# Cached keys and queries turned by block copies and 32x32 transposes instead of TensorE transposes, in an attention kernel on one core

**Profiler page.** How to read it: one execution, slowest core, us unless ns; L and a number is a source line. 1 busy time by engine, 2 the same in 40 slices (tenths; PEclk the granted TensorE clock), 3 DMA queues, 4 the chain that set the end, 5 groups by cost and what they waited for, 6 DMA issues and landing times.

```text
span 1165.1 us, 20371 instructions
## 1 busy us (share of the span) xinstructions
PE 1129.3 (97%) x6720; PEld 991.0 (85%) x6720; DVE 931.3 (80%) x2680; ACT 751.3 (64%) x2144; POOL 645.5 (55%) x765
## 2 busy tenths in 40 slices
PE   5789999999999999999999999999999999999997
PEld 2678888888888888888988888888888888888885
DVE  8787787877878788887878778787787878888774
ACT  3476676766766676665766667676676667666563
POOL 7565465555655556555655556555565555655541
PEclk9899999999999999999999999999999999999999
DMA  5120120211112012021021212021011201201100
GB/s 198 55 91 19 37 73 19 91 37 27 65 37 89 21 37 73 19 91 37 19 73 37 73 38 73 20 91 37 25 67 38 87 24 37 73 19 46 55 19 28
DMA packets 15625, 61.07 MB, mean 52 GB/s; under 512 B 1824, under 2 KB 2464, under 8 KB 13600
## 3 DMA queue, kind: packets, MB, share of 16 engines
q0 software_dynamic: 9216, 33.56, 9.2%
q1 hardware_dynamic: 6304, 26.21, 6.3%
HBM read 57.67 MB, written 2.10 MB: 51 GB/s over the span
## 4 chain that ended last, share of the span: by engine, by line
PE 90%; DVE 6%; ACT 1%; issue 1%; ACTq 0%
PE score_ps L369 17%; PE proj_ps L297 13%; PE proj_ps L299 13%; PE proj_ps L298 13%; PE turn_ps L383 10%; PE o_ps L297 7%; PE o_ps L298 6%; PE o_ps L299 6%; PE score_ps L345 2%; PE turn_ps L359 2%; DVE pt_lo L688 1%; DVE wo_lo L254 1%; DVE wqkv_lo L254 1%; PE score_ps L350 1%; PE turn_ps L426 0%
## 5 line engine op out<-in xcount | busy, mean ns | idle before, releaser
L943 POOL TENSOR_SCALAR probs<-probs,row_inv 128x640 f32<-128x640 f32 x256 | 207.7, 814 | 258.8 <-DVE row_inv L710 258.7
L528 ACT ACTIVATE probs<-probs,row_bias,inv_rms 128x640 f32<-128x640 f32 x256 | 235.3, 919 | 86.4 <-DVE row_bias L705 85.7
L523 ACT ACTIVATE pt_hi<-turn_ps 128x512 fp32r<-128x512 f32 x320 | 188.7, 591 | 154.7 <-PE turn_ps L383 154.7
L688 DVE TENSOR_TENSOR pt_lo<-turn_ps,pt_hi 128x512 fp32r<-128x512 f32 x320 | 218.1, 686 | 59.8 <-ACT pt_hi L523 54.7
L698 DVE CUSTOM_DVE_ANT_0 probs<-score_ps,mask 128x640 f32<-128x640 f32 x256 | 208.8, 816 | 8.0 <-PE score_ps L369 1.3
L297 PE MATMUL proj_ps<-wqkv_hi,xt_hi 128*128 128x256 f32 (+1 forms) x512 | 179.4, 350 | 7.1 <-DVE xt_lo L802 7.1
L383 PE MATMUL turn_ps<-const,probs 128*128 128x128 f32 x1280 | 181.5, 272 | 1.5 <-POOL probs L943 1.2
L299 PE MATMUL proj_ps<-wqkv_hi,xt_lo 128*128 128x256 f32 (+1 forms) x512 | 173.7, 339 | 0.0
L298 PE MATMUL proj_ps<-wqkv_lo,xt_hi 128*128 128x256 f32 (+1 forms) x512 | 172.3, 336 | 0.0
L383 PEld LDWEIGHTS turn_ps<-const,probs 128*128 128x128 f32 x1280 | 152.9, 140 | 20.6 <-POOL probs L943 1.4
L297 PE MATMUL o_ps<-pt_hi,v_hi 128*128 128x512 f32 x320 | 132.9, 415 | 7.8 <-DVE pt_lo L688 7.8
(11 more groups left out here) (108 smaller groups left out, 2379.7 us busy)
## 6 DMA issues: line engine op xcount, KB each, us to landing
w_raw<-w_qkv SPq DMA_DIRECT2D x7, 1536.0 KB, 6.5
w_raw<-w_o SPq DMA_DIRECT2D x8, 1024.0 KB, 4.9
out<-acc SPq DMA_DIRECT2D x8, 256.0 KB, 2.0
probs<-x_t SPq DMA_DIRECT2D x2, 512.0 KB, 5.1
probs<-x_t SPq DMA_DIRECT2D x1, 1024.0 KB, 10.8
w_raw<-w_qkv SPq DMA_DIRECT2D x1, 1024.0 KB, 13.9
kv_raw<-kv,rows_now POOLq DMA_INDIRECT x64, 4.4
w_raw<-w_qkv SPq DMA_DIRECT2D x1, 512.0 KB, 7.2
```

What stands on the lines that cost most here:

```text
L523: nc.scalar.activation(pt_hi[:, (s.at + k) % 2, :], turn_ps[:, k % 2, :], ACT.Copy).then_inc(p_hi, 1)
L528: nc.scalar.activation(row, row, ACT.Exp, bias=row_bias[:, s.slot, h:h + 1], scale=inv_rms[:, s.slot, h:h + 1], accum_out=row_sum[:, s.slo ...
L688: nc.vector.tensor_tensor(pt_lo[:, slot, :], turn_ps[:, k % 2, :], pt_hi[:, slot, :].bitcast(F32), ALU.subtract).then_inc(p_lo, 1)
L943: nc.gpsimd.tensor_scalar(row, row, row_inv[:, s.slot, h:h + 1], 1.0, ALU.mult, ALU.mult).then_inc(p_scaled, 1)
```

**Old kernel.**

| what | before |
|---|---|
| median of 3 runs | 1166.95 us (1166.19 to 1167.83) |
| the profiled execution: its own time, span | 1166.86 us, 1165.1 us |
| busy: TensorE, VectorE, ScalarE, GpSimd | 97%, 80%, 64%, 55% |
| granted TensorE clock, mean | 0.993 of full speed |
| chain that ended last: TensorE, VectorE, ScalarE | 90%, 6%, 1% |
| GpSimd's sum of the rotated queries, L938 | 1294 ns, 64 times |
| DMA `out<-acc`, issue to landing | 2.0 us (median) |
| DMA packets, mean rate | 15625, 52 GB/s |

**Computes.**

```python
x = x + einsum('bnr,bor->bno', einsum('bni,bri->bnr', x, B[ids]), A[ids])
q, k, v = x @ Wq.T, x @ Wk.T, x @ Wv.T            # split into heads
q, k = rope(rmsnorm(q, q_w), pos), rope(rmsnorm(k, k_w), pos)
k_all = concat([k_cache[block_table], k]); v_all = concat([v_cache[block_table], v])
scores = where(valid, q @ k_all.T * SCALE, -1e30) # 128 queries x 640 keys, for each head
out = x + (softmax(scores) @ v_all) @ Wo.T
```

**Patch.** Cached keys and queries are no longer transposed on TensorE. For each, SyncE issues 16 copies from SBUF to SBUF, each of 32 partitions x 4 runs of 32 numbers, which put every 32x32 block of the 128x128 blocks into its mirrored place; then one VectorE instruction transposes all 32x32 blocks of a 128x512 tile within their places. Keys go from `kv_raw` to `key_blocks` (the tile `lora_bt`, reused) to `key_turned` (`lora_at`, reused), queries from `q_cos` to `q_sin` and back to `q_cos`. The high and low parts are then split off from SBUF and not from PSUM; the low part of the cached keys moves from VectorE to GpSimd. New keys stay with TensorE. The weight loads of SyncE move into its body, between these copies. The orders of the bodies of TensorE, ScalarE, VectorE and GpSimd change; of these, TensorE's is shown whole and the beginning of VectorE's.

```diff
+        key_blocks = lora_bt[:].rearrange("p c n -> p (c n)")
...
+        key_turned = lora_at
...
-            for g in range(HK):
-                if g:
-                    wait_weights(sp, g - 1, PIECES)
-                    sp.dma_start(w_raw[:], w_qkv[g]).then_inc(w_loaded, 16)
-                wait_weights(sp, g, IN_PIECES)
-                sp.dma_start(w_raw[:, 0:REP * HID], w_o[g]).then_inc(w_loaded, 16)
+            def move_blocks(s):
+
+                sp.wait_ge(gathered[s.slot], gather_count(s))
+                if s.at == 0:
+                    sp.wait_ge(down_done, 2)
+                else:
+                    sp.wait_ge(blocks_turned, s.count(1, 0))
+                for j in range(P // 32):
+                    for a in range(P // 32):
+                        sp.dma_start(key_blocks[32 * j:32 * j + 32, :].rearrange("p (q a c) -> p q a c", q=KT, a=P // 32)[:, :, a, :],
+                                     kv_raw[32 * a:32 * a + 32, s.slot, 0:KT, 32 * j:32 * j + 32]).then_inc(blocks_moved, 16)
+
+            def move_queries(s):
+
+                sp.wait_ge(q_ready, s.count(1, 1))
+                q = q_cos[:].rearrange("p h d -> p (h d)").rearrange("p (h j c) -> p h j c", h=REP, c=32)
+                blocks = q_sin[:].rearrange("p h d -> p (h d)").rearrange("p (h a x) -> p h a x", h=REP, x=32)
+                for j in range(P // 32):
+                    for a in range(P // 32):
+                        sp.dma_start(blocks[32 * j:32 * j + 32, :, a, :],
+                                     q[32 * a:32 * a + 32, :, j, :]).then_inc(q_moved, 16)
+
+            move_blocks(Step(0))
+
+            def body(i):
+                fetched, ahead = i + 3, i + 2
+                if i.at == -1:
+                    wait_weights(sp, 0, IN_PIECES)
+                    sp.dma_start(w_raw[:, 0:REP * HID], w_o[0]).then_inc(w_loaded, 16)
+                if ahead.real:
+                    move_queries(ahead)
+                if i.real and i.batch == 1 and i.group + 1 < HK:
+                    wait_weights(sp, i.group, PIECES)
+                if fetched.real:
+                    move_blocks(fetched)
+                if i.real and i.batch == 1 and i.group + 1 < HK:
+                    sp.dma_start(w_raw[:], w_qkv[i.group + 1]).then_inc(w_loaded, 16)
+                if i.real and i.batch == NB - 2 and i.group + 1 < HK:
+                    wait_weights(sp, i.group + 1, IN_PIECES)
+                    sp.dma_start(w_raw[:, 0:REP * HID], w_o[i.group + 1]).then_inc(w_loaded, 16)
+
+
+            bodies(body)
...
-            def turn_keys(s):
-
+            def turn_new_key(s):
...
-            def turn_queries(s):
-                if (s - 2).real:
-                    pe.wait_ge(p_lo, (s - 2).count(5, 4))
-                else:
-                    pe.wait_ge(kq_lo, (s - 1).count(3, 3))
-                pe.wait_ge(q_ready, s.count(1, 1))
-                for h in range(REP):
-                    last = nc.tensor.transpose(turn_ps[:, 1, h * P:(h + 1) * P], q_cos[:, h, :], ident)
-                last.then_inc(kq_turned, 1)
-
             def scores(s, h):
                 if h == 0:
-                    pe.wait_ge(kq_lo, s.count(3, 3))
+                    pe.wait_ge(kq_lo, s.count(1, 1))
+                    pe.wait_ge(queries_lo, s.count(1, 1))
+                    pe.wait_ge(keys_lo, s.count(1, 1))
...
                 before, after, ahead = i - 1, i + 1, i + 2
                 if ahead.real:
                     kv_projection(ahead)
+                if i.real:
+                    turn_probs(i, 0)
                 if i.at == -2:
                     lora_up(1)
                 if i.real:
-                    turn_probs(i, 0)
                     turn_probs(i, 1)
                 if after.real:
                     scores(after, 0)
                     scores(after, 1)
+                if ahead.real:
+                    q_projection(ahead)
                 if i.real:
                     weigh_values(i, 0)
                     turn_probs(i, 2)
-                if ahead.real:
-                    q_projection(ahead)
-                if i.at == -2:
-                    turn_residual()
-                if i.real:
                     weigh_values(i, 1)
                     turn_probs(i, 3)
+                if i.at == -2:
+                    turn_residual()
                 if after.real:
                     scores(after, 2)
+                    scores(after, 3)
                 if i.real:
                     weigh_values(i, 2)
-                if after.real:
-                    scores(after, 3)
-                if i.real:
                     turn_probs(i, 4)
+                if ahead.real:
+                    turn_new_key(ahead)
                 if before.real:
                     out_projection(before)
-                if ahead.real:
-                    turn_keys(ahead)
-                    turn_new_key(ahead)
-                    turn_queries(ahead)
                 if i.real:
                     weigh_values(i, 3)
                     weigh_values(i, 4)
+
 
...
             def split_keys(s):
-                act.wait_ge(kq_turned, s.count(3, 1))
-                nc.scalar.activation(kt_hi[:, 0:L], score_ps[:, 0, 0, :], ACT.Copy).then_inc(kq_hi, 1)
+                act.wait_ge(blocks_turned, s.count(1, 1))
+                act.wait_ge(scores_done, (s - 1).count(REP, REP))
+                nc.scalar.activation(kt_hi[:, 0:L], key_turned[:], ACT.Copy).then_inc(keys_hi, 1)
 
             def split_new_key(s):
-                act.wait_ge(kq_turned, s.count(3, 2))
+                act.wait_ge(kq_turned, s.count(1, 1))
                 nc.scalar.activation(kt_hi[:, L:NK], score_ps[:, 0, 1, 0:P], ACT.Copy).then_inc(kq_hi, 1)
 
             def split_queries(s):
-                act.wait_ge(kq_turned, s.count(3, 3))
-                nc.scalar.activation(qt_hi[:], turn_ps[:, 1, :], ACT.Copy).then_inc(kq_hi, 1)
+                act.wait_ge(q_turned, s.count(1, 1))
+                act.wait_ge(scores_done, (s - 1).count(REP, REP))
+                nc.scalar.activation(qt_hi[:], q_cos[:].rearrange("p h d -> p (h d)"), ACT.Copy).then_inc(queries_hi, 1)
...
-                dve.wait_ge(kq_turned, (s - 1).count(3, 3))
+                dve.wait_ge(queries_lo, (s - 1).count(1, 1))
...
+            def turn_queries(s):
+
+                dve.wait_ge(q_moved, s.count(256, 256))
+                nc.vector.transpose(q_cos[:].rearrange("p h d -> p (h d)"),
+                                    q_sin[:].rearrange("p h d -> p (h d)")).then_inc(q_turned, 1)
+
+            def turn_blocks(s):
+
+                dve.wait_ge(blocks_moved, s.count(256, 256))
+                if s.at:
+                    dve.wait_ge(keys_lo, s.count(1, 0))
+                nc.vector.transpose(key_turned[:], key_blocks).then_inc(blocks_turned, 1)
...
-                dve.wait_ge(kq_hi, s.count(3, 3))
-                nc.vector.tensor_tensor(qt_lo[:], turn_ps[:, 1, :], qt_hi[:].bitcast(F32),
-                                        ALU.subtract).then_inc(kq_lo, 1)
+                dve.wait_ge(queries_hi, s.count(1, 1))
+                nc.vector.tensor_tensor(qt_lo[:], q_cos[:].rearrange("p h d -> p (h d)"), qt_hi[:].bitcast(F32),
+                                        ALU.subtract).then_inc(queries_lo, 1)
...
 
             def body(i):
                 before, after, ahead = i - 1, i + 1, i + 2
-
                 in_used = i.real and i.batch == NB - 3 and i.group + 1 < HK
                 in_used_before = i.real and i.batch == NB - 2 and i.group + 1 < HK
                 out_used = 0 < i.group < HK and i.batch == 0
                 out_used_before = 0 < i.group < HK and i.batch == 1
-                if ahead.real:
-                    rotate_k(ahead)
                 if i.at == -2:
                     for c in range(CH):
                         sum_input(1, c)
+                if ahead.real:
+                    rotate_k(ahead)
+                if i.at == -2:
                     dve.wait_ge(rope_ready, 1)
+                if ahead.real:
+                    turn_blocks(ahead)
                 if i.at == -1:
                     dve.wait_ge(mask_ready, 3)
                     dve.wait_ge(x1_lo_rest, CH)
                     dve.wait_ge(resid_turned, NB)
                 if in_used_before:
                     lo_weights(nc.vector, w_lo_dve, i.group + 1, 5)
+                if i.real:
+                    lo_probs(i, 0)
+                if after.real:
+                    mask_scores(after, 0)
+                    mask_scores(after, 1)
+                if i.real:
+                    lo_probs(i, 1)
+                if ahead.real:
+                    newton(ahead, slice(REP, REP + 1), k_guessed, k_newton, k_scale_ready)
                 if out_used_before:
                     lo_weights(nc.vector, w_lo_dve, i.group, 7)
-                if i.real:
-                    lo_probs(i, 0)
-                    lo_probs(i, 1)
-                if after.real:
```

(174 more changed lines are left out.)

**Effect.** The edit cost 69.9% of the run time.

The changed kernel takes 1982.95 us (median of 4 runs, 1977.97 to 1986.51), the kernel before 1167.21 us; the ratio is 1.699, with a 95% interval of 1.695 to 1.703. It is slower by 816 us.

A forecast was written before the change was run, and what follows sets the result against it. A loop holding all 32 copy issues was to bind: 9.3 us plus 10.6 to 15.0 gives 20 to 24 us a step; at 23, 5.7 us more times 62 steps, about 355, plus some ten: 1530 us, range 1310 to 1760.

The forecast's parts named there:

- What the change removes: On TensorE: two groups of four transposes fewer, 0.88 us a step, 56 us over 64 steps, unless something else binds.
- The loop: SyncE's 32 copies, VectorE's wait and rotation, GpSimd's addition close one turn a step: 20 to 24 us against 17.3.
- The terms beside the issues: In the loop: landing 2.0 us, addition 1.3, block transpose 0.7, VectorE's work about 5.3; together 9.3 us.
- the price of an issue: On SyncE's queue: 0.33 us alone, every 0.47 us in a row; 10.6 to 15.0 us for 32 copies.
- the strongest way to the other side: On SyncE's queue: 32-partition copies issue in under 0.2 us, loop fits in 16.4 us, about 1110 us; chance of faster 0.12.

**Why the prediction was right in its direction and wrong in its size.**

The main cause of the measured outcome: SyncE issues 32 copies in each step, one after another at 0.645 us, and all 32 lie in a loop that must be run through once a step. The turn shown in the profile takes 29.3 us where TensorE needed 17.3 us a step before. With the same bytes moved by 8 issues a step and everything else unchanged (so that the blocks were not put in place) the kernel took 1137.4 us and not 1982.95 us.

- *What the change removes.* Eight TensorE transposes a step, 0.88 us, 56 us over 64 steps, were forecast to be lost behind a new limit. So it was: TensorE's share of the chain went from 90% to 5%. With 8 issues a step 30 us of the 56 appear in the time (1137.4 against 1167.4 us).
- *The loop.* Copies of queries, copies of the next key blocks, landing, VectorE's transpose at the head of its body, its work up to the rotation of the next queries, GpSimd's sum, and again the copies of queries: the chain after shows just these pieces in this order. With the keys' transpose moved behind the rotation and every copy kept, the kernel took 1600.8 us, 382 us less: that place of one wait decides whether the key copies lie in the loop.
- *The terms beside the issues.* Landing 2.0 us was forecast and 1.86 measured, the transpose 0.7 and 0.6, VectorE's work up to the end of the rotation 5.3 and 5.1, GpSimd's sum 1.3 and 1.3. Together 9.3 forecast, 9.0 in the chain (29.29 less 20.29).
- *The step that failed: the price of an issue.* It was taken as 0.33 to 0.47 us, from issues of weight loads that stood alone and from the first loads of the kernel, 10.6 to 15.0 us for 32. It measured 0.60 us and 0.04 between two, 20.6 us for 32. The forecast of 1530 us rests on 23 us a step, in which the issues had 13.7 us (23 less 9.3); the 6.9 us more, times 64, are 442 us, and 1530 and 442 give 1972, near the 1983 measured. By the same sum the top of the range, 1760 us, allows 0.55 us an issue, so it had no room for 0.645. The kernel before showed such issues in the same row of first loads (start us, us, instruction):

```profile
4.09 0.62 SPq L275 DMA_DIRECT2D w_raw<-w_qkv  x1
4.75 0.61 SPq L276 DMA_DIRECT2D const<-consts  x1
5.40 0.72 SPq L277 DMA_DIRECT2D probs<-x_t  x1
6.17 1.02 SPq L278 DMA_DIRECT2D w_raw<-w_qkv  x1
```

  They come 0.65 to 0.77 us apart, and the last, the load of the first group's query weights, takes 1.02 us. The forecast took its price from the loads ahead of them, at 0.47 us, and left these out.
- *What the price is not.* With one run per partition for four, at the same bytes and number of copies, an issue took 591 ns and not 601, and the kernel 1947.7 us. With four times the bytes in a copy it took 601 ns. Nor were the DMA engines full: the copies took 15.3% of their time while they were being issued. The Trainium skill, page "DMA: Bandwidth & Descriptors", section "Rules for kernel authors", advises to coalesce many small transfers into one large, since under 64 KB one pays mostly overhead. The trace agrees: the query copies of 16 KB and of 64 KB both took 601 ns to issue, and 1.8 and 1.9 us from issue to landing (medians).
- *What it is, stays open.* The same load of output weights, unchanged between the kernels, took 0.33 us to issue before and 0.53 us in the change, where it comes right behind copies. With the orders of the change kept and all copies taken out it took 0.33 us again. Its rows (ns, min/median/max) before, in the change, and without the copies:

```profile
L285 SPq DMA_DIRECT2D w_raw<-w_o x8: 327/328/337, 30.6 to 997.7; - x8
```

```profile
L324 SPq DMA_DIRECT2D w_raw<-w_o x7: 517/534/542, 306.8 to 1750.4; - x7
```

```profile
L318 SPq DMA_DIRECT2D w_raw<-w_o x7: 328/328/328, 175.8 to 1004.0; - x7
```

  So a load is dearer beside the copies, and not by its new place in the program alone. But the queue's being busy just before is not the whole reason either: in the change a copy that came after 7.8 us without an issue (at 1035.95 us) still took 0.59 us. No run separated the reasons.
- *The rivals.* The new orders of the bodies are not the cause: with both transposes back on TensorE in these orders the kernel took 1171.3 us, 4 us over before. Nor are copies dear merely by being there: with only the keys moved by copies, 16 a step, it took 1223.4 us, so half of the copies cost about 50 us and not half of the 816. A gain by a copy that issues in under 0.2 us, the strongest way to the other side, was ruled out by the 0.60 us that an issue took; with 8 issues a step, which leave the blocks unplaced, the kernel was in fact faster than before.

**What to carry to other kernels.**

Count the issues on one queue in a step, price each by issues that stand in a row on that queue, with the longest of them as the upper bound, and not by one that stood alone, and add them up as an engine's time: here 32 of 0.645 us, 20.6 us, were more than TensorE's whole step of 17.3 us. Then look which waits stand at the head of an in-order body: here a wait for key copies, which are issued behind the query copies, stood ahead of the work that the next query copies need; that put all 32 into the loop, and moving the wait behind that work took 382 us off. Small copies that differ only in their partitions should be merged into fewer issues wherever their placing allows, since four times the size did not change what an issue cost here.

**What the runs showed of the hardware that was not expected.**

An issue on SyncE's queue in a row of them took 591 to 601 ns at the median, for 32 partitions with four runs of 128 bytes, for 32 partitions with one run of 512 bytes and for 128 partitions with one run of 512 bytes alike. Now and then one took 1.5 us and more (in the change up to 1820 ns).

TensorE's granted clock fell after TensorE had stood idle. Windows of the change, in us (busy time and instructions of each engine, granted clock, DMA share, GB/s):

```profile
1006.00:1018.00 12.00, 9.63 (x60) 8.41 (x58) 4.94 (x16) 4.93 (x16) 6.54 (x7) 1.00 0.15 22
1018.00:1028.80 10.80, 7.39 (x24) 6.29 (x24) 2.64 (x7) 3.01 (x9) 1.75 (x3) 0.68 0.34 73
```

From 1018 to 1028.8 us, the stretch in which VectorE waits 7.20 us for the key blocks, the granted clock averages 0.68 of full speed, and over the whole execution 0.816. Within it TensorE takes up work again after 5.04 us without any, and then runs at half the clock (first its timeline, then windows as above):

```profile
1020.68 0.87 PE L396 MATMUL score_ps<-kt_hi,qt_hi 128*128 128x320 f32 x2 [5.04 <-issue]
```

```profile
1016.00:1018.00 2.00, 0.00 (x0) 0.00 (x0) 0.00 (x0) 0.00 (x0) 0.00 (x0) 1.00 0.19 27
...
1020.00:1022.00 2.00, 1.32 (x5) 1.35 (x6) 1.64 (x5) 1.15 (x5) 0.28 (x1) 0.50 0.17 26
```

In the change this costs little, for TensorE is 5% of the chain. With the keys' transpose moved back in VectorE's body it lay on the chain, right behind a wait of TensorE's of 4.73 us for the queries (the chain, then windows):

```profile
1016.91 3.54 PE score_ps L396 x12
1020.45 0.43 PE proj_ps L339
...
1022.30 0.23 PE proj_ps L341
```

```profile
1016.90:1020.45 3.55, 3.54 (x13) 3.55 (x14) 2.62 (x8) 2.01 (x8) 1.76 (x3) 0.50 0.16 24
...
1022.00:1023.90 1.90, 1.90 (x10) 1.58 (x9) 0.69 (x6) 0.62 (x2) 1.05 (x2) 1.00 0.71 203
```

Twelve score matmuls took 3.54 us there, and 1.76 us in the kernel with 8 issues a step; the projection's matmuls took 0.43 us, and from 1022 us on 0.23. The granted clock of 0.50 is the lower level of 1.2 GHz, that of 1.00 the higher one of 2.4 GHz.
